# Attention half: the scores of two maxima placed earlier, the input's statistics split in two on VectorE

## What was changed

In iteration g TensorE computes the scores for the maximum of column 0 of the next group ahead of G0 instead of behind the output product O, and those of column 1 behind O instead of behind K1. VectorE reduces column 0 ahead of the statistics, and column 1 right behind the residual. The statistics are cut in two: `layernorm_stats` keeps the four `bn_stats`, and the seven small operations that make mean and variance become `layernorm_moments`, called behind the denominators of column 2. Ahead of the loop, both parts still follow each other.

```diff
                 last.then_inc(stats_done, 1)
 
+            def layernorm_moments(it, u):
                 aggregate(it, u, stats_done, 1.0 + EPS_LN, EPS_C * EPS_LN, var_ready)
...
                     gate_values(*before, 3)
+                if span.next1:
+                    column_max(it, u + 1, 0)
                 if span.next3:
                     layernorm_stats(*third)
...
                     residual(*before, count("O"))
                 if span.next1:
-                    column_max(it, u + 1, 0)
+                    column_max(it, u + 1, 1)
                 if span.next2:
                     project_qk("Q1", u, high("Q1"))
                 gate_values(it, u, 0)
-                if span.next1:
-                    column_max(it, u + 1, 1)
                 if span.next2:
                     project_qk("K1", u, high("K1"))
                 if span.next1:
                     column_max(it, u + 1, 2)
                 denominators(it, u, 1)
                 denominators(it, u, 2)
+                if span.next3:
+                    layernorm_moments(*third)
...
                 attend_scores(1)
+                next_scores(0)
                 feature("G0")
                 if span.follows:
                     pe.wait_ge(gated_ready, after(*before, COLS, COLS))
                     bank_free(it, u, "O")
                     output_item(1 - u, ring[:, PAR["O"], :])
-                next_scores(0)
+                next_scores(1)
                 feature("Q1")
 
                 attend_scores(2)
                 feature("K1")
-                next_scores(1)
                 value("V1")
```

More of the change, by code:

```diff
@@ L933, in _ @@
             layernorm_stats(0, 0)
+            layernorm_moments(0, 0)
             norm_first()
@@ L938, in _ @@
             layernorm_stats(0, 1)
+            layernorm_moments(0, 1)
             for item in ("Q1'", "Q0'", "K0'", "K1'"):
@@ L942, in _ @@
             layernorm_stats(1, 0)
+            layernorm_moments(1, 0)
             input_lo(act_read.prologue("XT"), 1)
```

## The program it belongs to

```python
h = _ln_c(x)                                  # over the channels
xn = _layernorm(h) * ln_gamma + ln_beta
Q, K, V = (xn @ W for W in (Wq, Wk, Wv))      # 8 heads of 32
G = sigmoid(xn @ Wg + bg)
scores = einsum('bsihd,btihd->bihst', Q, K) / sqrt(32)
attn = softmax(scores, axis=-1)               # over t, for each column i
vals = G * einsum('bihst,btihd->bsihd', attn, V)
x = x + vals @ Wo + bo
```

## The kernel as it stood

| what | value |
| --- | --- |
| median of 3 runs | 1054.52 us (1049.61 to 1056.49) |
| the profiled execution | 1051.7 us, its span 1049.9 us |
| TensorE busy in the span | 985.3 us (94%) |
| VectorE, ScalarE, GpSimd busy | 792.0, 746.7, 601.0 us |
| TensorE busy from 300 to 400 us | 99.47 of 100 us, granted clock 1.00 |
| GpSimd idle for the variance, whole span | 290.7 us in 32 waits |

### One profiled run, no edit

How to read it: one execution, slowest core, us unless ns; L and a number is a source line. 1 busy time by engine, 2 the same in 40 slices (tenths; PEclk the granted TensorE clock), 3 DMA queues, 4 the chain that set the end, 5 groups by cost and what they waited for, 6 DMA issues and landing times.

```text
span 1049.9 us, 27826 instructions
## 1 busy us (share of the span) xinstructions
PE 985.3 (94%) x8961; PEld 781.2 (74%) x8961; DVE 792.0 (75%) x2194; ACT 746.7 (71%) x1379; POOL 601.0 (57%) x530
## 2 busy tenths in 40 slices
PE   3799999999999999999997899999999999999998
PEld 2577788887888888888775677777777777777776
DVE  5578787887877878778775687777777777777774
ACT  2477777777777777777765677777777777777775
POOL 5334352433525344353431777887778877788774
PEclk9799999999999999999999899999999999999999
DMA  3544535345353443535440455445554455544553
GB/s 102 133 119 97 130 92 130 101 110 124 89 138 95 116 118 93 140 91 120 102 92 17 155 189 189 154 151 168 187 186 153 149 174 187 181 154 151 177 187 115
DMA packets 68814, 140.52 MB, mean 134 GB/s; under 512 B 11760, under 2 KB 18608, under 8 KB 68784
## 3 DMA queue, kind: packets, MB, share of 16 engines
q1 hardware_dynamic: 68080, 139.94, 47.3%
q10 hardware_dynamic: 704, 0.20, 0.1%
HBM read 79.52 MB, written 9.96 MB: 85 GB/s over the span
## 4 chain that ended last, share of the span: by engine, by line
PE 55%; DVE 22%; issue 8%; DMA 6%; SPq 4%; ACT 4%; DVEq 1%; POOL 0%; POOLq 0%
PE bank L1049 8%; DVE row_max L745 6%; PE bank L1318 6%; PE bank L1051 6%; PE bank L1050 6%; PE bank L1098 5%; PE bank L1115 5%; PE bank L1101 5%; PE bank L1081 4%; SPq L273 3%; ACT bank L651 3%; PE bank L1089 3%; DMA spread<-comb_rows 3%; DVE scaled_h L994 2%; DVE qk_parts L739 2%
## 5 line engine op out<-in xcount | busy, mean ns | idle before, releaser
L471 POOL TENSOR_TENSOR scaled_lo<-scaled_h,scaled_hi 128x512 fp32r<-128x512 f32 x192 | 245.4, 1292 | 108.5 <-ACT scaled_hi L641 108.1
L651 ACT ACTIVATE bank<-bank,b_col 128x512 f32<-128x512 f32 x256 | 169.4, 662 | 113.1 <-PE bank L1051 110.9
L1049 PE MATMUL bank<-t_hi,w_hi 128*128 128x512 f32 x448 | 196.6, 439 | 3.9 <-DVE t_lo L733 2.5
L406 POOL TENSOR_TENSOR rstd<-var_eps,pow_half 128x4 f32<-128x4 f32 x32 | 32.6, 1019 | 290.7 <-DVE var_eps L720 290.7
L994 DVE TENSOR_TENSOR scaled_h<-bank,spread 128x512 f32<-128x512 f32 x192 | 132.0, 688 | 88.0 <-ACT bank L651 61.1
L1050 PE MATMUL bank<-t_lo,w_hi 128*128 128x512 f32 x448 | 178.4, 398 | 0.0
L1051 PE MATMUL bank<-t_hi,w_lo 128*128 128x512 f32 x448 | 178.4, 398 | 0.0
L745 DVE TENSOR_REDUCE row_max<-bank 128x8 bf16<-128x1024 f32 x128 | 156.2, 1221 | 11.4 <-PE bank L1081 7.6
L549 ACT ACTIVATE prob<-bank 128x1024 f32<-128x1024 f32 x128 | 130.4, 1019 | 5.1 <-PE bank L1089 5.1
L641 ACT ACTIVATE scaled_hi<-scaled_h 128x512 fp32r<-128x512 f32 x192 | 119.8, 624 | 9.5 <-DVE scaled_h L994 5.0
L526 ACT ACTIVATE qk_parts<-bank 128x512 bf16<-128x512 f32 x128 | 73.3, 598 | 55.8 <-PE bank L1051 55.7
(11 more groups left out here) (117 smaller groups left out, 2141.1 us busy)
## 6 DMA issues: line engine op xcount, KB each, us to landing
spread<-comb_rows SPq DMA_DIRECT2D x128, 512.0 KB, 5.2
stack<-qk_parts SPq DMA_DIRECT2D x384, 128.0 KB, 2.4
xres<-in_x_dram SPq DMA_DIRECT2D x32, 256.0 KB, 3.0
out_dram<-result SPq DMA_DIRECT2D x32, 256.0 KB, 6.4
comb_t<-comb_rows SPq DMA_DIRECT2D x64, 32.0 KB, 1.8
comb_rows<-comb_parts SPq DMA_DIRECT2D x32, 48.0 KB, 1.5
stack<-max_t SPq DMA_DIRECT2D x64, 4.0 KB
w_raw<-in_L_ffn_w_dram SPq DMA_DIRECT2D x1, 512.0 KB
```

Source lines behind the costliest of these rows:

```text
L471: nc.gpsimd.tensor_tensor(scaled_lo[:, e % RING_H, :], scaled_h[:, e % RING_H, :], scaled_hi[:, e % RING_H, :].bitcast(F32), ALU.subtract) ...
L651: nc.scalar.activation(hidden(e), hidden(e), ACT.Gelu, bias=b1_col[:, e:e + 1]).then_inc(act_ready, 1)
L1049: nc.tensor.matmul(dst, lhs_hi, rhs_hi, start=True, stop=False)
```

## Timing with the edit

New time over old: 1.2477, so slower.

The changed kernel took 1316.31 us, the median of four runs (1313.09 to 1317.39), against 1055.51 us of the kernel before: a ratio of 1.2477 with a 95% interval of 1.2421 to 1.2533. It is 261 us slower, and as many instructions as before do the same work (27826 in both profiles). Nearly all of the loss lies in the attention half: the last transpose of the input starts at 780.4 us, against 521.9 us in the kernel before.

What follows compares the result with a forecast made beforehand. The prediction took TensorE, almost never idle and at full clock, as the bound: 1054.5 us plus 29 groups times 6.4 us gave 1240 us, and 61 us of lost clock made 1301, say 1300 us, between 1235 and 1345 us.

Steps and rivals of the forecast that it cites:

- Whether the tokens were needed so soon: At TensorE's first transpose of the next group: tokens wanted there, 2.05 us slack; if needed a group later, about 1047 us.
- the sign: Whole kernel: 94% for slower by over 1%, 3% for within 1%, 3% for faster by over 1%.
- The delay: From denominators of column 2 through GpSimd to TensorE's transpose: tokens 6.66 us late, in 29 groups.
- The clock: TensorE after every stall: some 4.5 us at half clock, 2.1 us of lost work per group, 61 us in all.
- The step that failed: TensorE ahead of the scores of column 2: the new order takes away a 0.26 us wait in each group.

## Review

### Why the prediction was right, and where it was not

**The main cause.** The late moments made the kernel slower. GpSimd makes the normalised tokens of a group from the moments, in 5.83 us, and TensorE needs them as the first work of its next group. With the moments at the end of a group, TensorE waited about 6.6 us for them in each group, 190.4 us in 30 waits of the whole profile, and behind each wait it ran at a lower clock for a while. Of the 261 us, the waits make about 193 us and the clock 69 us, measured by filling the waits. With the late moments alone in the old kernel it took 1302.45 us against 1056.7 us; with the moments put back and the rest of the change kept it took 1117.64 us.

**Whether the tokens were needed so soon** was the point on which the sign hung: the prediction read from the trace that the tokens made in one group are transposed at the start of the next, with 2.05 us to spare, and named 1047 us as the time if they were needed a group later. They were not. The delay was forecast from the old rows as 1.07 us to GpSimd's start and 5.85 us on GpSimd, 6.66 us of wait in a group; it measured 1.05 and 5.83 us, and with the wait filled by other matmuls, so that the clock held, a group took 23.15 us, 6.65 us more than the 16.5 us before.

**The clock.** The prediction put 61 us on a clock that falls in each wait (4.5 us at half clock, 2.1 us lost a group). The mechanism was right and the size too small. Half clock for 4.5 us loses 2.25 us and not 2.1, and no row shows the 4.5 us: the early stretch that the prediction read, 4 us at a granted 0.65, has 2.8 us at half clock. The profile after shows the 6.6 us behind a wait at a granted 0.52 and 0.68 by turns, so 6.3 and 4.2 us at half clock, and the transposes start at 319.04, 345.16 and 370.24: groups of 26.12 and 25.08 us, against 23.15 us at full clock. With the wait filled by 24 matmuls on constant data the granted clock was 1.00 and the kernel took 1247.3 us, 69 us less than the changed one. So the term was 8 us too small.

The Trainium skill, "TensorE: Matmul & The Clock Gate", in its section "Terms", prices time at a reduced clock as that time multiplied by the share of clock that is missing. By the mean clocks, 0.894 over 1314.6 us and 0.988 over 1049.9 us, the changed kernel has 254 us more at half clock, which by that rule would be an estimated 127 us. Filling the wait gave back 69 us, and the measurement decides: the windows show granted clocks of 0.71 and 0.80 inside the waits themselves, where TensorE had no work to slow down.

**The step that failed** is the 0.26 us that the prediction counted as saved in a group, as if the new order of the maxima took a wait away and cost nothing. That wait, ahead of the scores of column 2, did go, but in the changed kernel V1 (a projection of the values on TensorE) waits instead, until VectorE has made the subtraction of Q1, which now stands behind a reduction:

```profile
333.03 0.39 PE L1056 MATMUL bank<-t_lo,w_hi 128*128 128x512 f32 x1
333.26 0.40 PE L1057 MATMUL bank<-t_hi,w_lo 128*128 128x512 f32 x1
333.87 0.38 PE L1055 MATMUL bank<-w_hi,t_hi 128*128 128x256 f32 x1 [0.22 <-DVE qk_parts L740]
```

The row gives 0.22 us of idle time by a modelled end, but V1 starts 0.61 us behind the last matmul of K1, where that one started 0.23 us behind the one ahead of it: 0.38 us lost. So nothing was saved: with the waits filled a group was longer by 6.65 us and not by 6.4. With this term at nothing the prediction's sum without the clock is 1054.5 + 29 x 6.66 = 1248 us and not 1240, beside the measured 1247.3 us.

Alone, the order is no gain but costs 61 us (1117.64 us): in that kernel the scores of column 0 come before SyncE's copies into the stack, which they read, have landed. That these copies set the cost is read from the traces; no run took them off SyncE's queue. The prediction did not look at that queue. That it did not miss the time by it is luck: in the changed kernel the wait for the tokens covers the wait for the copies, and from 100 to 500 us the scores of column 0 wait for none. The whole change took 1316.31 us, 14 us more than the late moments alone. Those 14 us come with a mean clock of 0.894 against 0.902 and the same wait for tokens (190.4 and 190.3 us). In the two profiles about 9 us of them lie ahead of the last transpose of the input (780.4 against 771.4 us) and about 6 us behind it (534.2 against 528.5 us). With the new order alone the stretch behind it also took 534.5 us, and 528.0 us in the kernel before, so these 6 us seem to belong to the order, though each is one profile. Why the lower level lasted longer was not settled.

### What to carry to other kernels

Before a small piece of work is moved to where its engine has time, follow what it feeds through the other engines to the next in-order wait, and compare the delay with the slack there: here seven operations of 0.2 us each stood at the head of a 6.9 us chain with 2.05 us of slack. When the consumer is TensorE, price a wait of several microseconds above its length: here the work behind a wait of 6.6 us started at the lower clock, and 193 us of waits cost another 69 us. And moving a consumer earlier needs the same look at its producers, the copies of the DMA queue among them; a cost found there can hide behind a larger wait, so the parts of a change need not sum to the whole.

### What the runs showed of the hardware that was not expected

Matmuls that compute nothing of use made the kernel 69 us faster, by keeping the granted clock at 1.00 through a wait of 6.6 us. An idle TensorE of 1.04 us in each group, in that kernel, left the clock at 1.00, while with column 0's scores alone moved, 1.8 us of idle in each group came with a mean of 0.93 to 0.95.
